# Blocks 0 and 1 share one pass over the quantised second FFN; key stores, steady mixes and scale loads move

### Which function is being tuned?

```python
def layer(x):                                  # per batch element: 4096 x 1024, f32
    xn = ln(x, ln1_g, ln1_b); xp = shift(xn)   # shift by one position in the sequence
    k = (xn*mix_k + xp*(1-mix_k)) @ Wk         # 1024 x 1024 each
    v = (xn*mix_v + xp*(1-mix_v)) @ Wv
    r = sigmoid((xn*mix_r + xp*(1-mix_r)) @ Wr)
    a = x + (r * wkv(k, v, time_decay, time_first)) @ Wo    # wkv: a scan along the sequence
    yn = ln(a, ln2_g, ln2_b); yp = shift(yn)
    kk = relu((0.5*yn + 0.5*yp) @ Wfk)**2      # first FFN: 1024 -> 4096 -> 1024
    a = a + sigmoid(yn @ Wfr) * (kk @ Wfv)
    x = ln(x + a)
    # second FFN: weights are int32 codes with one f32 scale per 128 rows of a column
    w1 = (fc1_q - 128) * fc1_scales;  w2 = (fc2_q - 128) * fc2_scales
    f = silu(ln(x, gamma, beta) @ w1 + fc1_bias) @ w2 + fc2_bias
    return ln(x + (x + 0.5*f))
```

### What was edited?

The stages (0,1) and (1,1) become two joint stages that hold both blocks' rows at once: the first does hidden columns 0 to 2047 for both blocks, the second columns 2048 to 4095. Each int32 tile is loaded once, rescaled once and used for both blocks; the tiles are still stored, for the blocks from 2 on. In the first joint stage the first eight units use tiles 0 to 3 for block 0, the next eight the same tiles for block 1, and then every tile serves four units in a row. The down product is summed in two halves: the first joint stage writes its partial sum to SBUF, the second adds its own to it. Block 0's sum lies in the buffers `rr`, so block 2's receptance of the first FFN (`fr`) moves into stage (2,0), behind the store of block 0's output. The bf16 copies of the first sixteen key tiles are stored from ScalarE's queue, after the second relu of the tile, in place of SyncE's queue. From block 3 on, the mixes of the steady blocks begin two units later (seven in block 3) and follow each other a little closer; block 3's key products move to units 34 to 47. The loads of the scales and of the selection matrix go from SyncE's place behind `ident` to behind block 1's x tiles and first weights.

```diff
-ROWS = {0: [(1, 0)], 1: [(1, 64), (2, 0)], 2: [(2, 64)], 3: [(2, 128)]}
+ROWS = {0: [(1, 0)], 1: [(1, 64), (2, 0)], 2: [(2, 64)], 3: [(2, 128)], 4: [(2, 192), (3, 0)]}
...
     if b == 2:
         ku = [28, 29, 31, 32, 34, 35, 37, 38]
         p.update(k=ku, v=[u + 1 for u in ku], bn=[2, 3, 4, 5], rs=9, z=[10] * 4, za=[11] * 4, tr=14,
+                 fr=[197 + i for i in range(8)],
                  mix=[14 + 3 * n // 4 for n in range(16)] + [70 + c for c in range(8)],
                  r=[84 + 3 * c for c in range(8)], t=[84 + 3 * c for c in range(8)])
     else:
-        p.update(bn=[0, 1, 2, 3], rs=5, z=[6, 6, 7, 7], za=[7, 7, 8, 8], tr=11,
-                 mix=[11 + 5 * n // 6 for n in range(24)],
+        p.update(bn=[0, 1, 2, 3], rs=5, z=[6, 6, 7, 7], za=[7, 7, 8, 8], tr=13,
+                 mix=[13 + 3 * n // 4 for n in range(24)],
                  r=[48] * 4 + [67, 69, 71, 72], t=[64, 64, 65, 66, 68, 70, 72, 73])
+    if b == 3:
+        ku = [34, 35, 37, 38, 40, 41, 43, 47]
+        p.update(za=[14, 14, 15, 15], tr=18, mix=[18 + 2 * n // 3 for n in range(24)], k=ku,
+                 v=[u + 1 for u in ku])
     return p
...
+JOINT_UP = [[(t, blk, mm) for t0, t1, nb in ((0, 4, 0), (0, 4, 1)) for t in range(t0, t1)
+             for blk in (nb,) for mm in range(2)]
+            + [(t, blk, mm) for t in range(4, 8) for blk in range(2) for mm in range(2)],
+            [(t, blk, mm) for t in range(8) for blk in range(2) for mm in range(2)]]
...
+def joint_tile(s):
+    h, i = divmod(s, 16)
+    return 8 * h + i if i < 8 else 16 + 8 * ((i - 8) // 4) + 4 * h + i % 4
...
+def joint_steps(h):
+    at = [[] for _ in range(48)]
+    first = {2: 0, 3: 2, 4: 6, 5: 10, 6: 16, 7: 20} if h == 0 else {2: 2, 3: 6, 4: 10, 5: 14,
+                                                                    6: 18, 7: 22}
+    for i in range(2, 18):
+        s = 16 * h + i
+        if s >= 32:
+            continue
+        for u in range(4):
+            if i < 8:
+                pair = (h == 0 and i < 4) or (h == 1 and i == 7)
+                unit = first[i] + (u // 2 if pair else u)
+            elif i < 12:
+                unit = 24 + 2 * (i - 8) + u // 2
+            else:
+                unit = (33, 36, 40, 41, 43, 45)[i - 12] + (u // 2)
+            at[unit].append((s, u))
+    return at
+
+
+JOINT_STEPS = [joint_steps(h) for h in range(2)]
...
+            def joint_up(pos, o):
+                h = pos - 2
+                t, blk, mm = JOINT_UP[h][o]
+                tile = weights(pos, t)
+                if o >= 4:
+                    pe.wait_ge(a_up, 32 * pos + o - 3)
+                elif h == 0:
+                    pe.wait_ge(v_d, 12 + o + 1)
+                else:
+                    pe.wait_ge(v_jz, 12 + o + 1)
+                if t == 0 and mm == 0:
+                    pe.wait_ge(a_evC, 2 * blk + 2)
+                    pe.wait_ge(v_evC, 6 * blk + 6)
+                src = turned_of(blk)
+                for k in range(KT):
+                    c0 = 1024 * mm + 128 * k
+                    ins = pe.matmul(ps[o % 4][:], tile[:, c0:c0 + 128],
+                                    src[:, 512 * k:512 * (k + 1)],
+                                    start=(k == 0), stop=(k == KT - 1))
+                ins.then_inc(p_up, 1)
+
+            def joint_down(pos, g, q, j):
+                h, hf, blk = pos - 2, g // 2, g % 2
+                tile = weights(pos, 8 + 4 * hf + q)
+                pe.wait_ge(a_up, 32 * pos + 32)
+                if q == 0 and g:
+                    before = 16 * h + 4 * (g - 1) + j + 1
+                    pe.wait_ge(v_acD if h else v_jz, before - 16 * h)
+                for u in range(4):
+                    m = 16 * blk + 4 * q + u
+                    ins = pe.matmul(ps[j][:], hid[:, 512 * m + 128 * j:512 * m + 128 * (j + 1)],
+                                    tile[:, 512 * u:512 * (u + 1)],
+                                    start=(q == 0 and u == 0), stop=(q == 3 and u == 3))
+                if q == 3:
+                    ins.then_inc(p_jd, 1)
+                elif blk and j == TT - 1:
+                    ins.then_inc(p_jq, 1)
+
+            def joint_stage(pos):
+                steps = JOINT_STEPS[pos - 2]
+                for unit in range(32):
+                    joint_up(pos, unit)
+                    for s, u in steps[unit]:
+                        scale(s, u)
+                    rows.to(pos, unit)
+                for unit in range(32, 48):
+                    g, q = divmod(unit - 32, 4)
+                    n = len(steps[unit])
+                    for j in range(TT):
+                        joint_down(pos, g, q, j)
+                        for s, u in steps[unit][n * j // 4:n * (j + 1) // 4]:
+                            scale(s, u)
+                    rows.to(pos, unit)
+                rows.to(pos, 48)
+
...
+                    if b == 2:
+                        act.wait_ge(out_d[0][j], 16)
...
+            def joint_stage(pos):
+                h = pos - 2
+                for o in range(32):
+                    t, blk, mm = JOINT_UP[h][o]
+                    m = 16 * blk + 2 * t + mm
+                    table(SILT)
+                    act.wait_ge(p_up, 32 * pos + o + 1)
+                    act.activation(out=hid[:, 512 * m:512 * (m + 1)], in_=ps[o % 4][:],
+                                   func=AF.Silu, bias=vcol(FB1, 16 * h + 2 * t + mm)
+                                   ).then_inc(a_up, 1)
+                    if h == 0 and o % 3 == 2 and o < 12:
+                        between(1, o // 3)
+                    if h == 0 and o == 5:
+                        evict_c(1, 0)
+                    rows.to(pos, o)
+                rows.to(pos, 47)
+                for j in range(TT if h else 0):
+                    final(0, j)
+                rows.to(pos, 48)
...
                         act.activation(out=h, in_=ps[m % 4][:], func=AF.Relu).then_inc(a_up, 1)
+                        if pos == 0 and m % 2:
+                            n = fseq(0, m // 2)
+                            act.wait_ge(ring[n][1], ring[n][2])
+                            act.dma_start(out=sff[0][0][m // 2],
+                                          in_=wF[n % NF][:]).then_inc(stF[n % NF], 16)
...
+            def joint_evict(h, g, j):
+                hf, blk = g // 2, g % 2
+                a = joint_acc(blk, j, hf)
+                ve.wait_ge(p_jd, 16 * h + 4 * g + j + 1)
+                if h == 0:
+                    ve.wait_ge(g_b2, 4 * blk + j + 1)
+                    ve.scalar_tensor_tensor(out=a, in0=half(acc[blk][j], hf), scalar=2.0,
+                                            in1=ps[j][:], op0=OP.mult,
+                                            op1=OP.add).then_inc(v_jz, 1)
+                else:
+                    ve.wait_ge(v_jz, 4 * g + j + 1)
+                    ve.tensor_tensor(out=a, in0=a, in1=ps[j][:], op=OP.add).then_inc(v_acD, 1)
+
...
+            def joint_stage(pos):
+                h = pos - 2
+                for unit in range(48):
+                    for s, u in JOINT_STEPS[h][unit]:
+                        dequant(s, u)
+                    if h == 0 and unit == 5:
+                        evict_c(1, 0)
+                    rows.to(pos, unit)
+                    g, q = divmod(unit - 32, 4)
+                    if unit >= 32 and q == 3:
+                        for j in range(TT):
+                            joint_evict(h, g, j)
+                        for j in range(TT if h else 0):
+                            joint_stats(g, j)
+                        if h and g >= 2:
+                            root_second(g - 2)
+                rows.to(pos, 48)
 
...
+            def joint_stage(pos):
+                h = pos - 2
+                for unit in range(48):
+                    for s in stored_at(h, unit):
+                        t = joint_tile(s)
+                        store_f(FPRE + 64 + s, sff[1][t // 16][t % 16], v_dq, 4 * s + 4)
+                    for t in freed_at(h, unit):
+                        next_load(pos, t)
+                    rows.to(pos, unit)
+                rows.to(pos, 48)
...
             load_x(0, 3)
             sp.dma_start(out=ident[:], in_=identd).then_inc(c_id, 16)
-            for w, sd in ((0, s1d), (1, s2d)):
-                for g in range(3):
-                    sp.dma_start(out=scales_in(w)[32 * g:32 * (g + 1), :],
-                                 in_=sd).then_inc(c_sc[w], 16)
-            sp.dma_start(out=sel[:], in_=seld).then_inc(c_sel, 16)
             sp.wait_ge(ldF[5], 16)
...
                 load_x(1, j)
             for i in range(NA):
                 load_a(1, i)
+            for w, sd in ((0, s1d), (1, s2d)):
+                for g in range(3):
+                    sp.dma_start(out=scales_in(w)[32 * g:32 * (g + 1), :],
+                                 in_=sd).then_inc(c_sc[w], 16)
+            sp.dma_start(out=sel[:], in_=seld).then_inc(c_sel, 16)
             rows = Rows(attention)
...
```

(132 more changed lines are left out.)

49 lines of the change are left out of this document (21 added, 28 removed).

### Where does the old version spend its time?

One profiled execution on the slowest core, in us unless ns is written; L12 is line 12 of the kernel. 1 busy time (PEld: TensorE's weight loads), 2 busy tenths in 40 slices (PEclk: granted clock), 3 DMA queues, 4 the chain that ended last, 5 costly groups with the idle time before them and its releaser, 6 DMA issues.

```text
span 2493.3 us, 36991 instructions; the slowest of 8 cores (2472.5 to 2493.3 us)
## 1 busy us (share of the span) xinstructions
PE 2390.5 (96%) x11072; PEld 1081.8 (43%) x11072; DVE 1227.1 (49%) x2195; ACT 822.9 (33%) x1334; POOL 205.5 (8%) x168
## 2 busy tenths in 40 slices
PE   5789999789999999999999999999999999999998
PEld 2334434334444444444444444444444444444454
DVE  6867665566433664346633655326543466333212
ACT  5354153141221614234241523216142252413041
POOL 1210210121010001100011001100011000110010
PEclk9999999899999999999999999999999999999999
DMA  9999678999755645565546645556455655455453
GB/s 181 255 223 226 160 186 194 190 221 224 233 171 193 191 137 183 177 205 173 170 139 205 210 148 173 170 188 197 143 169 167 204 194 163 151 161 178 136 177 127
DMA packets 203720, 454.72 MB, mean 182 GB/s; under 512 B 98128, under 2 KB 98128, under 8 KB 203536
## 3 DMA queue, kind: packets, MB, share of 16 engines
q1 hardware_dynamic: 189136, 399.93, 50.8%
q0 software_dynamic: 14400, 52.44, 13.4%
HBM read 422.94 MB, written 60.82 MB: 194 GB/s over the span
## 4 chain that ended last, share of the span: by engine, by line
PE 78%; DMA 9%; DVE 5%; SPq 3%; issue 2%; ACT 2%; POOL 0%; DVEq 0%; ACTq 0%; POOLq 0%
PE ps L551 33%; PE ps L510 26%; PE ps L453 4%; PE ps L435 4%; PE ps L428 4%; PE ps L470 4%; PE ps L391 3%; SPq L1365 2%; DMA wF<-wo 1%; DMA s_fr<-wF 1%; DMA wF<-wfk 1%; PE ps L569 1%; DVE bsA L831 1%; DMA TC<-z 1%; DMA TA<-z 1%
## 5 line engine op out<-in xcount | busy, mean ns | idle before, releaser
L551 PE MATMUL ps<-wF,hid 128*128 128x512 bf16 x4096 | 919.7, 380 | 11.9 <-DMA wF<-wfv 10.3
L551 PEld LDWEIGHTS ps<-wF,hid 128*128 128x128 bf16 x4096 | 400.8, 98 | 499.0 <-issue 19.0
L510 PE MATMUL ps<-TB,wF 128*128 128x512 bf16 x2048 | 457.4, 382 | 17.3 <-DMA wF<-wfk 8.9
L510 PE MATMUL ps<-TC,wF 128*128 128x512 bf16 x1984 | 446.2, 381 | 4.3 <-ACT hid L798 3.7
L510 PEld LDWEIGHTS ps<-TB,wF 128*128 128x128 bf16 x2048 | 200.8, 98 | 264.5 <-issue 28.0
L510 PEld LDWEIGHTS ps<-TC,wF 128*128 128x128 bf16 x1984 | 194.6, 98 | 241.5 <-issue 11.7
L800 ACT ACTIVATE hid<-ps,vec 128x512 bf16<-128x512 f32 x256 | 175.4, 690 | 340.6 <-PE ps L510 340.4
L1112 DVE SCALAR_TENSOR_TENSOR acc<-acc,ps 128x512 f32<-128x512 f32 x64 | 43.7, 687 | 358.1 <-PE ps L551 358.1
L798 ACT ACTIVATE hid<-ps 128x512 bf16<-128x512 f32 x256 | 151.8, 594 | 190.1 <-PE ps L510 188.9
L1269 POOL TENSOR_TENSOR acc<-acc,b2q 128x1024 f32<-128x1024 f32 x32 | 75.5, 2358 | 1377.3 <-ACT acc L769 1377.3
L1165 DVE TENSOR_TENSOR hid<-hid 128x512 bf16<-128x512 bf16 x256 | 108.2, 428 | 110.9 <-ACT hid L798 110.8
(11 more groups left out here) (120 smaller groups left out, 1856.8 us busy)
## 6 DMA issues: line engine op xcount, KB each, us to landing
wF<-s_w SPq DMA_DIRECT2D x224, 512.0 KB, 3.9
wF<-s_fk SPq DMA_DIRECT2D x112, 512.0 KB, 5.0
wF<-s_fv SPq DMA_DIRECT2D x96, 512.0 KB, 3.5
wA<-s_kv SPq DMA_DIRECT2D x56, 512.0 KB, 4.5
x<-xcore SPq DMA_DIRECT2D x32, 512.0 KB, 7.4
wF<-wfv POOLq DMA_DIRECT2D x32, 512.0 KB, 9.1
wF<-q POOLq DMA_DIRECT2D x32, 512.0 KB, 10.8
s_w<-wF SPq DMA_DIRECT2D x32, 512.0 KB, 8.8
```

Source lines behind the costliest of these rows:

```text
L510: ins = pe.matmul(up_bank(pos, m)[:], tile[:, o:o + 128], src[:, 512 * k:512 * (k + 1)], start=(i == 0), stop=(i == KT - 1))
L551: ins = pe.matmul(ps[j][:], hid[:, 512 * m + 128 * j:512 * m + 128 * (j + 1)], tile[:, 512 * u:512 * (u + 1)], start=(m == 0), stop=(m == 31))
```

### How long did it take before?

| | |
|---|---|
| time, median of three runs (lowest, highest) | 2495.38 us (2494.91, 2571.08) |
| the profiled execution, its own time | 2494.88 us |
| its span on the slowest core (core 5) | 2493.3 us |
| spans of the eight cores | 2472.5 to 2493.3 us |
| TensorE matmuls busy | 2390.5 us, 96% of the span |
| VectorE / ScalarE / GpSimd busy | 1227.1 / 822.9 / 205.5 us |
| DMA moved | 454.72 MB, 182 GB/s on average |
| chain that ended last | TensorE 78%, DMA 9%, VectorE 5% |

### What was expected?

TensorE was taken to bound the kernel, except in block 0's second FFN, where it waits for rescaled tiles and int32 loads. 2495 - 13 + 5 - 2 gave about 2485 us, range 2470 to 2499.

### Faster or slower?

Run time stayed within half a per cent, up by 0.2%.

The changed kernel took 2502.48 us (median of 14 runs, 2499.36 to 2641.82), the kernel before 2496.98 us (14 runs on the same chip). Some executions ran with one die at a lower clock; the ratios here, and the ratios and medians of the experiments, leave them out. The ratio is 1.002, with a 95% interval of 1.0013 to 1.0028: 0.2%, about 5 us, slower. The profiled execution took 2500.91 us, its span on the slowest core (core 4) is 2499.4 us.

The account below looks back on a forecast made before the run.

Parts of the forecast that it names:

- 13 us of relief: Second FFN of blocks 0 and 1: halved int32 tile demand and 32 fewer 512 KB loads remove 9.8 + 3.3, about 13 us.
- 5 us of new costs: Joint stages: waits for last activations, about 1 us twice, and tight tiles, 2 to 3 us; entered as +5.
- 2 us from the mixes: Later steady mixes may take 0 to 4 us off 12.0 us of waits for activations; entered as -2.
- VectorE's 16 extra evictions are hidden: Joint stages: VectorE's 16 extra evictions were claimed to be hidden, with no time added for them.
- the waits for the last activation: Each joint stage waits for its last activation before the first down step, about 1 us twice.
- those for a tight tile: Joint stages: tiles 2, 3 and 6 are still needed tightly, costing 2 to 3 us.
- 9.8 us of waits for rescaled tiles: Block 0's second FFN: of 12.0 us of waits, about 2.2 us in the previous stage's tail stay; 9.8 us go.
- 3.3 us of slow matmuls after them: Block 0's second FFN: a lower granted clock after waits, at two places, costs 3.3 us, which the change removes.
- The key stores: ScalarE stores a key tile only after its use; the 8.9 us for key weights may move either way by 5 us.
- The strongest way to slower: Key slots refilled 8.8 us later and block 2's receptance awaiting the output store: about 15 us more waiting, near 2500 us.

### Why was the prediction wrong?

The prediction was 2485 us, 10 us faster, from 13 us of relief in the second FFN of blocks 0 and 1, 5 us of new costs and 2 us from the mixes. The kernel became 5 us slower. The main cause: in the joint stages TensorE waits for rescales and evictions that stand in VectorE's queue behind attention work of block 2. With that work moved to other units (and with it the receptance products that the gates wait for, and one tile's scale matmuls), the two joint stages fell from 296.4 to 282.9 us and the kernel from a ratio of 1.002 to 0.9963, about 14 us.

- **The step that failed: "VectorE's 16 extra evictions are hidden", and with it the new costs of 5 us.** Their busy time is small, but VectorE works one queue in order. The Newton steps and normalisation, 6.6 us, stood ahead of a rescale and cost 4.61 us of waiting and a lower clock after it; the sums ahead of an eviction cost 2.56 us; a gate that waits for ScalarE, ahead of an eviction, 2.36 us. None of these was in the sum. A fourth wait, 1.54 us behind two rescales ahead of the evictions of their own unit, is not new: the kernel before has the same. The Trainium skill ("DVE: scalar operands, raw-bit mode, write accounting and state across instructions", 5. Flops that outlive an instruction) states that VectorE's queue is one in-order queue; the timeline, with 6.6 us of attention work between two rescales, agrees. The two new costs that the sum did name were there in about their size: the waits for the last activation took 1.3 us (about 2 forecast), those for a tight tile 2.1 us (2 to 3 forecast).
- **The relief was over-sized, because the waits were read as waits for loads.** The forecast took off 9.8 us of waits for rescaled tiles and 3.3 us of slow matmuls after them, as if the int32 loads held all of these tiles. On the core that it was read from, a rescale waited for a load once, 4.45 us, and on the other cores 0 to 3.7 us. The other waits for rescales in that stage, 1.82, 1.44 and 1.57 us, came while VectorE had other work ahead in its queue; fewer loads do not remove those, and the 1.82 us stands in the changed kernel too. So the kernel before already showed, at a smaller size, what sank the change. That the demand for int32 tiles falls and the waits for them go was right: a tile lands in 6.6 us instead of 10.8, and no rescale waits for a load.
- **What the joint stages are worth.** With VectorE's work moved as above, the two stages took 282.9 us against 290.3 before (64 moved matmuls taken out), 7.4 us less for the same number of matmuls. The forecast after its new costs was 8 us. That the two are near is in part luck, since in that kernel waits of 1.44, 1.54 and 1.57 us are gone too, which were not waits for loads. 5.2 us of idle time (core 1) stayed there, of it 1.82 at the start, 0.5 twice before the down steps and about 1.05 twice for a tile.
- **The sum looked at one of two stages.** Stage (1,1) ran at the full pace before: 640 matmuls at 0.2157 us are 138.0 us, and it took 138.1 us. Half of the rescales moved into it, and there was nothing to win there, only to lose: its successor took 147.5 us with about as many matmuls (632), and 138.5 us with VectorE's work moved as above.
- **The moved receptance.** Block 2's 64 receptance matmuls, worth 13.8 us, went into stage (2,0); the forecast named that only as part of the slower case. Without those 64 matmuls the stage took 149.8 us, against 145.5 in a kernel with the later mixes and without the joint stages, so 4.3 us. That kernel also lacked the changed plan of block 3, so the 4.3 us are not shown to be the receptance's alone. Core 5 of the changed kernel shows two parts of them, a wait of a receptance product (L562) for its weight tile, and slow up products (L599) after it:

```profile
802.37 1.03 PE L562 MATMUL ps<-wA,TA 128*128 128x512 bf16 x4
805.94 1.73 PE L562 MATMUL ps<-wA,TA 128*128 128x512 bf16 x4 [2.55 <-DMA wA<-s_fr]
807.47 2.91 PE L599 MATMUL ps<-TB,wF 128*128 128x512 bf16 x8
```

- **The mixes.** 0 to 4 us were forecast for beginning the steady blocks' mixes two units later. In the changed kernel stages (2,1) to (6,1) gained 3.3 us, inside that; with the joint stages left out, stages (2,0) to (6,1) took 6.9 us less than before, and the kernel 2483.8 us against 2492.8 on the same chip. So the change holds a part that gains some 9 us of the kernel's time by these medians, and the joint stages as placed, with what moved along, took that and 5 us more.
- **The key stores** were given 5 us either way. With them and the scale loads put back the ratio was 1.0013 (0.9977 to 1.005) instead of 1.002, and the first two stages together 2.7 us shorter; the timings do not tell that from nothing.
- **The strongest way to slower** named 2500 us from key stores and from the wait for block 0's output. The time was right by luck: putting the key stores back shortened the first stages by no more than those 2.7 us, and no wait of TensorE or ScalarE for the output store shows in stage (2,0) of core 5.

### What carries over to other kernels?

When work is moved so that a bottleneck engine waits for an off-path engine, count that engine's queue in order, not its busy share: list what stands ahead of each rescale or eviction, and compare its length with how far the consumer can run ahead (two PSUM banks here). Do the same for each wait of the kernel before, and see what the off-path engine was doing then, before a wait is put down to the loads behind it. Long attention blocks belong into units that need nothing of that engine. And a stage that runs at full pace has only something to lose when a neighbour's load is spread over it.

### What did the runs show of the hardware beside that?

VectorE's tiny instructions are dear in a queue: in the changed kernel a 128x4 Newton step is 0.16 us, but the next starts some 0.27 us after its start (718.13 and 718.39 us), so twelve of them and a copy held the queue from 718.13 to 721.81 us, longer than four normalisations of 128x1024 (2.98 us).
